# A graph network on one core: SyncE fetches one of 25 gathered columns of every second group row by row

### What does this kernel compute?

```python
def _L0_gnn_ref(x, edge_index, edge_attr, Wl, bl, Wn, bn):
    src, dst = edge_index
    e_proj = edge_attr @ Wl + bl
    msg = jax.nn.relu(x[src] + e_proj)
    agg = jax.ops.segment_sum(msg, dst, num_segments=x.shape[0])
    return (x + agg) @ Wn + bn

def _gat(x, src, dst, ea, W, a_s, a_d, a_e, We, b):
    h = (x @ W.T).reshape(n, H, C)
    alpha = leaky_relu(a_src[src] + a_dst[dst] + a_edge, 0.2)
    amax = segment_max(alpha, dst, num_segments=n)
    ex = jnp.exp(alpha - amax[dst])
    den = segment_sum(ex, dst, num_segments=n)
    alpha = ex / den[dst]
    out = segment_sum(alpha[:, :, None] * h[src], dst, num_segments=n)
    return out.reshape(n, H * C) + b
...
h = jnp.maximum(_layernorm(x), 0.0)
x = x + _L0_gnn_ref(h, ...)
h = jnp.maximum(_layernorm(x), 0.0)
out = relu(_bn(_gat(h, ..., W1, ...), gamma, beta))
out = _bn(_gat(out, ..., W2, ...), gamma, beta)
return x + relu(out + h)
```

### What was edited?

In groups 0, 2, 4, ... of a pass, except the last one, GpSimd gathers 24 columns. The 25th column is fetched by SyncE: it loads the 128 indices of that column into one partition of `row_idx`, reads them into registers 32 at a time, and issues one DMA per row, 128 in all, with the source address from the register. Half of these are issued in the step of SyncE's loop that belongs to the even group and half in the next step, one round (four groups) ahead of their use. Gathered rows have four buffers in place of two, in all three passes. The loops of the engines go over four groups in place of two, ScalarE waits for a store just before it writes that buffer again, the one-hot counts of the message pass end after 60 groups plus five in a row, and setup's semaphores are freed behind a barrier.

```diff
...
@@ -14,6 +14,10 @@
 PAIRS = GROUPS // 2
 QUADS = GROUPS // 4
 AHEAD = 4
+FEW = G - 1
+ROWS = P // 2
+LOADS = 32
+QHALF = QUADS // 2
 NP, NJ = 125, 100
 HC = C + 1
 ACC = H * HC
...
@@ -158,20 +157,43 @@
     with eng.Fori(0, QUADS) as i:
         for q in range(AHEAD):
             body(q, 4 * i + q, i)
-    body(0, 4 * QUADS, QUADS)
-
-
-def run_halves(eng, first, between, second, close=None):
-
-    for start, end, body in ((0, HALF, first), (HALF, PAIRS, second)):
+    body(0, 4 * QUADS, QUADS, last=True)
+
+
+def run_halves(eng, first, between, second):
+
+    for start, end, body in ((0, QHALF, first), (QHALF, QUADS, second)):
         with eng.Fori(start, end) as i:
-            for k in range(2):
-                body(k, 2 * i + k, i)
-            if close is not None:
-                close(i)
+            for q in range(AHEAD):
+                body(q, 4 * i + q, i)
         if start == 0:
             between()
-    second(0, 2 * PAIRS, PAIRS)
+    second(0, 4 * QUADS, QUADS, last=True)
+
+
+def alone(q):
+
+    return q % 2 == 0
+
+
+def tiles_of(q, last):
+
+    return G if last or not alone(q) else FEW
+
+
+def tiles_before(q, i, last):
+
+    return i * tiles_of(q, False) + tiles_of(q, last)
+
+
+def fetch_rows(nc, m, sp, rows, table, a, lo, done):
+
+    for start in range(lo, lo + ROWS, LOADS):
+        _, nodes = nc.values_load_multi_w_load_instructions(
+            m.row_idx[0:1, a, start:start + LOADS], engines=[mybir.EngineType.SP], min_val=0, max_val=N - 1,
+            skip_runtime_bounds_check_because="they are numbers of nodes")
+        for e, node in enumerate(nodes):
+            sp.dma_start(rows[start + e:start + e + 1, FEW, :], table[bass.ds(node, 1), :]).then_inc(done, 16)
 
 
 def layer_norm(nc, dve, x, y, sq, stat, cols, std_wanted, std_ready, nth):
...
@@ -624,8 +654,13 @@
             def load_idx(q, g):
                 sp.dma_start(m.idx[:, q, :], src_v[:, bass.ds(g * G, G)]).then_inc(m.idx_in[q], 16)
 
+            def load_row_idx(a, g):
+                sp.dma_start(m.row_idx[:, a, :], row_v[bass.ds(g * G + FEW, 1), :], allow_slow_non_contiguous=True).then_inc(m.row_idx_in[a], 16)
+
             for q in range(AHEAD):
                 load_idx(q, q)
+            for a in range(2):
+                load_row_idx(a, 2 * a)
             sp.dma_start(dst_all, dst_v).then_inc(dst_in, 16)
             sp.dma_start(ew_all, m.edge_w.rearrange("(p f) -> p f", p=P)).then_inc(ew_in, 16)
 
...
@@ -643,12 +678,30 @@
                     sp.sem_inc(m.turn, 1)
                     load_attr(q % 2, 4 * i + q + 2)
 
+                def more_rows(q, i):
+                    a = q // 2
+                    if alone(q):
+                        sp.wait_ge(m.row_idx_in[a], 16 * (i + 1))
+                        sp.sem_inc(m.turn, 1)
+                    fetch_rows(nc, m, sp, rows_g[2 * a], m.relu_table, a, 0 if alone(q) else ROWS, rows_in[a])
+
                 for k in range(2):
                     load_attr(k, k)
-                with sp.Fori(0, QUADS - 1) as i:
+                for q in range(AHEAD):
+                    more_rows(q, 0)
+                for a in range(2):
+                    load_row_idx(a, 4 + 2 * a)
+                with sp.Fori(0, QUADS - 2) as i:
                     for q in range(AHEAD):
                         more_idx(q, i)
                         more_attr(q, i)
+                        more_rows(q, i + 1)
+                        if not alone(q):
+                            load_row_idx(q // 2, 4 * i + q + 7)
+                for q in range(AHEAD):
+                    more_idx(q, QUADS - 2)
+                    more_attr(q, QUADS - 2)
+                    more_rows(q, QUADS - 1)
                 more_idx(0, QUADS - 1)
                 for q in range(3):
                     more_attr(q, QUADS - 1)
@@ -664,14 +717,13 @@
             nc.gpsimd.iota(m.chunk_tmp[:, 5, :].bitcast(I32), pattern=[[1, LO]], base=0, channel_multiplier=0).then_inc(lanes_ready, 1)
 
 
-            def body(q, g, i):
-                k = q % 2
+            def body(q, g, i, last=False):
                 pool.wait_ge(m.idx_in[q], 16 * (i + 1))
-                pool.wait_ge(projected, READY + 2 * (4 * i + q) - 2)
+                pool.wait_ge(projected, 2 * (4 * i + q) + 2)
                 pool.sem_inc(m.turn, 1)
-                for t in range(G):
-                    pool.indirect_dma_start(rows_g[k][:, t, :], None, m.relu_table,
-                                            bass.IndirectOffsetOnAxis(m.idx[:, q, t:t + 1], 0)).then_inc(gathered[k], 16)
+                for t in range(tiles_of(q, last)):
+                    pool.indirect_dma_start(rows_g[q][:, t, :], None, m.relu_table,
+                                            bass.IndirectOffsetOnAxis(m.idx[:, q, t:t + 1], 0)).then_inc(gathered[q], 16)
 
             def between():
 
...
@@ -700,20 +752,23 @@
                 zero = m.one_hot[:, slot, 0, :]
                 nc.tensor.matmul(ps_count, zero[:, 0:HI], zero[:, HI:HI + LO], start=(slot == 0), stop=False).then_inc(counted, 1)
 
-            def project(k, g, n):
-
-                pe.wait_ge(attr_in[k], 16 * (n + 1))
+            def project(q, g, i, last=False):
+
+                k = q % 2
+                pe.wait_ge(attr_in[k], 16 * (2 * i + q // 2 + 1))
                 for half, (lo, hi) in enumerate(SPLIT):
                     pe.wait_ge(relued, 2 * g + half + 1)
                     for t in range(lo, hi):
                         nc.tensor.matmul(proj[:, (t - lo) * D:(t - lo + 1) * D], attr[k][:, t, :], m.w_edge[:, :],
                                          start=(t - lo) % BANK == 0, stop=False)
                     if half == 0:
-                        pe.wait_ge(gathered[k], 16 * G * (n + 1))
+                        pe.wait_ge(gathered[q], 16 * tiles_before(q, i, last))
+                        if alone(q) and not last:
+                            pe.wait_ge(rows_in[q // 2], 16 * P * (i + 1))
                     for t in range(lo, hi, BANK):
                         end = min(t + BANK, hi)
                         last_one = nc.tensor.matmul(proj[:, (t - lo) * D:(end - lo) * D], m.ident[:, :],
-                                                    rows_g[k][:, t:end, :].rearrange("p g c -> p (g c)"),
+                                                    rows_g[q][:, t:end, :].rearrange("p g c -> p (g c)"),
                                                     start=False, stop=True)
                     last_one.then_inc(projected, 1)
 
...
@@ -748,14 +805,10 @@
                     nc.scalar.activation(terms[:, :, 1 + lo:1 + hi],
                                          proj[:, 0:(hi - lo) * D].rearrange("p (g c) -> p c g", c=D), ACT.Relu).then_inc(relued, 1)
                 act.wait_ge(scanned, g + 2)
+                act.wait_ge(stored[k], 16 * (2 * i + q // 2 + 1))
                 nc.scalar.activation(rows_out[k], sums[k][:, :, 1:W].rearrange("p c g -> p g c"), ACT.Copy).then_inc(rows_ready, 1)
                 act.wait_ge(rows_ready, g + 1)
                 act.dma_start(out_v[:, bass.ds(g * G, G), :], rows_out[k]).then_inc(stored[k], 16)
-
-            def close(i):
-
-                for k in range(2):
-                    act.wait_ge(stored[k], 16 * (i + 1))
 
             def between():
 
...
@@ -1182,38 +1242,60 @@
                 sp.dma_start(adst_in[k], adst_v[:, bass.ds(g * G, G), :]).then_inc(inputs_in[k], 16)
                 sp.dma_start(weight_in[k], w_v[:, bass.ds(g * G, G)]).then_inc(inputs_in[k], 16)
 
+            def load_row_idx(a, g):
+                sp.dma_start(m.row_idx[:, a, :], row_v[bass.ds(g * G + FEW, 1), :], allow_slow_non_contiguous=True).then_inc(m.row_idx_in[a], 16)
+
             def more_idx(q, i):
-                sp.wait_ge(gathered[q % 2], 16 * G * (2 * i + q // 2 + 1))
+                sp.wait_ge(gathered[q], 16 * tiles_before(q, i, False))
                 sp.sem_inc(m.turn, 1)
                 load_idx(q, 4 * i + q + AHEAD)
 
             def more_inputs(q, i):
-                sp.wait_ge(used[q % 2], 2 * i + q // 2 + 2)
+                sp.wait_ge(used[q % 2], 2 * i + q // 2 + 3)
                 sp.sem_inc(m.turn, 1)
                 load_inputs(q % 2, 4 * i + q + 2)
+
+            def more_rows(q, i):
+                a = q // 2
+                if alone(q):
+                    sp.wait_ge(m.row_idx_in[a], 16 * (i + 1 + (layer + 1) * QUADS))
+                    sp.sem_inc(m.turn, 1)
+                fetch_rows(nc, m, sp, rows_g[2 * a], m.att_table, a, 0 if alone(q) else ROWS, rows_in[a])
 
             for q in range(AHEAD):
                 load_idx(q, q)
             for k in range(2):
                 load_inputs(k, k)
-            with sp.Fori(0, QUADS - 1) as i:
+            for a in range(2):
+                load_row_idx(a, 2 * a)
+            for q in range(AHEAD):
+                more_rows(q, 0)
+            for a in range(2):
+                load_row_idx(a, 4 + 2 * a)
```

(95 more changed lines are left out.)

### What does the profiler show before the change?

How to read it: one execution, slowest core, us unless ns; L and a number is a source line. 1 busy time by engine, 2 the same in 40 slices (tenths; PEclk the granted TensorE clock), 3 DMA queues, 4 the chain that set the end, 5 groups by cost and what they waited for, 6 DMA issues and landing times. The chain is left out here.

```text
span 12904.1 us, 53633 instructions
## 1 busy us (share of the span) xinstructions
PE 2267.2 (18%) x11505; PEld 1752.2 (14%) x11505; DVE 4066.7 (32%) x4414; ACT 2572.2 (20%) x2494; POOL 9549.8 (74%) x9891
## 2 busy tenths in 40 slices
PE   3555555444444200000000000030000000000001
PEld 2444444333333100000000000020000000000000
DVE  5455452111112233333333333323333333333333
ACT  1221222221221122222222222102222222222220
POOL 5777777777777777777777777667777777777775
PEclk7666665555555555555555555555555555555555
DMA  4333333333331122222222222212222222222221
GB/s 125 78 82 78 77 83 78 78 83 78 78 83 45 35 61 61 61 63 60 61 63 60 61 63 61 60 21 58 63 60 60 61 63 61 61 63 60 60 61 45
DMA packets 521761, 842.44 MB, mean 65 GB/s; under 512 B 304969, under 2 KB 308773, under 8 KB 512994
## 3 DMA queue, kind: packets, MB, share of 16 engines
q0 software_dynamic: 321088, 345.00, 13.2%
q10 hardware_dynamic: 59874, 339.77, 6.5%
q1 hardware_dynamic: 140762, 157.27, 5.3%
HBM read 487.01 MB, written 358.56 MB: 66 GB/s over the span
## 5 line engine op out<-in xcount | busy, mean ns | idle before, releaser
L1215 POOL DMA_INDIRECT work<-att_table,idx x6250 | 5928.6, 949 | 1915.9 <-issue 1904.1
L673 POOL DMA_INDIRECT work<-relu_table,idx x3125 | 2956.1, 946 | 961.4 <-issue 952.0
L1286 DVE TENSOR_TENSOR work<-work 128x100 f32<-128x100 f32 x250 | 82.9, 332 | 4700.8 <-DMA work<-att_table,idx 4700.8
L1376 PE MATMUL psum<-ident,chunk_tmp 128*68 128x128 f32 x2 | 0.9, 426 | 8061.5 <-DVEq L1436 8061.5
L843 DVE TENSOR_TENSOR_SCAN work<-work,psum 128x1664 f32<-128x1664 f32 x125 | 452.5, 3620 | 2627.8 <-ACT psum L748 2627.8
L1376 PEld LDWEIGHTS psum<-ident,chunk_tmp 128*68 128x68 f32 x2 | 0.3, 132 | 8061.9 <-DVEq L1436 8061.9
L709 PE MATMUL psum<-w_edge,stream 65*128 65x64 f32 x6250 | 1057.4, 346 | 172.2 <-ACT psum L748 172.2
L709 PEld LDWEIGHTS psum<-w_edge,stream 65*128 65x128 f32 x6250 | 1018.2, 258 | 332.7 <-ACT psum L748 331.1
L715 PE MATMUL psum<-work,ident 128*128 128x512 f32 x1000 | 745.2, 901 | 1750.5 <-DMA work<-relu_table,idx 1750.5
L1301 DVE TENSOR_TENSOR_SCAN work<-work,psum 128x1768 f32<-128x1768 f32 x250 | 959.1, 3837 | 22.7
L1298 DVE TENSOR_TENSOR psum<-work,psum 128x1700 f32<-128x1700 f32 x250 | 799.2, 3197 | 430.5 <-ACT work L1234 430.5
(11 more groups left out here) (216 smaller groups left out, 2904.6 us busy)
## 6 DMA issues: line engine op xcount, KB each, us to landing
edge_rows<-work ACTq DMA_DIRECT2D x250, 900.0 KB, 3.7
stream<-in_edge_attr SPq DMA_DIRECT2D x125, 800.0 KB
edge_sums<-work ACTq DMA_DIRECT2D x125, 800.0 KB, 3.4
work<-att_table,idx POOLq DMA_INDIRECT x6250, 2.4
work<-relu_table,idx POOLq DMA_INDIRECT x3125
work<-adst_edges SPq DMA_DIRECT2D x250, 50.0 KB, 1.8
att_table<-work SPq DMA_DIRECT2D x10, 703.1 KB
work<-att_table SPq DMA_DIRECT2D x2, 3515.6 KB
```

Source lines behind the costliest of these rows:

```text
L673: pool.indirect_dma_start(rows_g[k][:, t, :], None, m.relu_table, bass.IndirectOffsetOnAxis(m.idx[:, q, t:t + 1], 0)).then_inc(gathered[k] ...
L1215: pool.indirect_dma_start(rows_g[k][:, t, :], None, m.att_table, bass.IndirectOffsetOnAxis(m.idx[:, q, t:t + 1], 0)).then_inc(gathered[k], 16)
```

### How long did it take before?

| | |
|---|---|
| time, median of 3 | 12902.23 us (12899.79 to 12903.97) |
| the profiled execution: time, span | 12905.96 us, 12904.1 us |
| busy: POOL | 9549.8 us (74%) |
| busy: DVE | 4066.7 us (32%) |
| busy: ACT | 2572.2 us (20%) |
| busy: PE | 2267.2 us (18%) |
| software DMA queue q0 | 321088 packets, 13.2% of 16 engines |
| the two hardware DMA queues, q10 and q1 | 59874 and 140762 packets, 6.5% and 5.3% |

### What happened to the run time?

New time over old: 1.1034, so slower.

| | before | after |
|---|---|---|
| time, median | 12902.42 us | 14235.93 us |
| ratio | | 1.1034, 95% interval 1.1018 to 1.105 |
| profiled execution, span | 12904.1 us | 14230.6 us |
| POOL busy | 9549.8 us (74%) | 9351.5 us (66%) |

The change costs 1334 us, against a forecast of 218 us gained.

What follows compares the result with a forecast made beforehand. The prediction took GpSimd's gathers to set the pace in the edge passes. From 12902 us it took 233 for 186 gathers and added 15 for the three passes' starts and ends: 12684 us, range 12650 to 13400.

Steps and rivals of the forecast that it cites:

- What a gather of GpSimd is worth: Edge passes: each gather costs GpSimd 1.255 us, all on the path, so 186 fewer save 233 us.
- Four buffers bring little: Edge passes: four buffers for gathered rows give little, since GpSimd does not wait for a buffer; no size given.
- The time of a row: SyncE's loop: a one-row transfer takes 0.43 us from one start to the next.
- The 0.69 us issue of ScalarE from setup: Setup: one issue took 0.69 us, so 0.55 us for a row on SyncE was not far off.
- The sum: SyncE, per pair of groups: 61.5 us less 3.0 for seven other issues leaves 0.457 us per row; 0.43 fits.
- rival: SyncE becomes the limit: 0.55 us per row with register reads, 73.4 us a pair, 14890 us; chance of slower 0.39.

### Why was the prediction wrong?

**The main cause.** SyncE became the engine that sets the pace. Its instructions for a round of four groups, 256 rows, take 139.6 us, while GpSimd needs 122.4 to 122.9 us for its 98 gathers (measured in the two runs where SyncE had time to spare) and needed 125.2 us for 100 before. SyncE does its work in order, so the index load that GpSimd needs stands behind 64 row issues; GpSimd waited 1675 us for indices in 363 places, and less the gaps that these replace (111 us) and the 186 gathers taken out (233 us) this is 1331 of the 1334 us lost. With half of the rows, and so half of the reads, the kernel took 12673.28 us; with all rows but the registers read only once in a pass, 12673.51 us; with all rows, fresh addresses and no reads, 12719.92 us; with the registers read 16 at a time in place of 32, 14486.3 us (one run). SyncE's own work in a round was 76 to 78, 98 to 101, 122 to 125 and 142 to 143 us in these four. Up to the 122.4 to 122.9 us of GpSimd it cost nothing; beyond that the time followed it.

**What a gather of GpSimd is worth: right.** The forecast gain for the 186 gathers taken out was 233 us. Where SyncE was fast enough (half of the rows, or registers read once) the kernel was 227 us faster than the one before beside it.

**Four buffers bring little: right.** With them alone, and all gathers on GpSimd, the kernel took 12908.89 us, ratio 1.0007 (0.9998 to 1.0017).

**The time of a row: right in sum.** The prediction took 0.43 us from the spacing of SyncE's loads. Measured were 108.4/256 = 0.42 us: an issue of 0.24 on average, two register instructions of 0.037 and 0.029, the rest gaps. The 0.69 us issue of ScalarE from setup, which it feared, did not return: the median issue of a row was 0.23 us.

**The term that was missing: this step failed.** The sum said that a pair of groups leaves 0.457 us per row after SyncE's other seven issues, and that 0.43 fits. It put nothing in for reading 128 values into registers, four reads of 2.1 us in a pair, and nothing for the loop itself. A pair's 54.2 us of rows (half of 108.4), 8.4 us of reads, and 7.2 us of other issues, the branch and longer gaps where 3.0 were counted make 69.8 us against the 61.3 us of GpSimd's 49 gathers. Even with no row dearer than foreseen, it was over by 8.5 us a pair, and 186 pairs make 1581 us, close to the 1564 us that the waits for indices added. The reads are the larger part: with all rows and address instructions but without the reads, SyncE's round was 125.0 us in the last pass and the kernel took 12719.92 us. The prediction knew of the reads, but only in its rival, where they stood for a dearer row; at (69.8 - 3.0)/128 that row is 0.52 us, near the rival's 0.55. The rival's 14890 us was the nearer forecast, in part by luck: it leaned on the 0.69 us issue, which played no part.

**The trace before bounded the missing term from below.** The trace of the kernel before has one such read, of a single value, right ahead of the passes:

```profile
L1560 SPq TENSOR_LOAD <-unordered x1: 472/472/472, 83.3 to 83.3; - x1
```

Four reads at that lower bound are 1.9 us for a pair, and the slack of the sum was 58.5 - 128 x 0.43 = 3.5 us. So this line alone did not foretell the loss, but it used up more than half of the slack before the other 31 values of each read and the loop's branch were counted. That little slack beside a term of unknown size did not support the chance of 0.58 on faster. The Trainium skill, "DMA: Bandwidth & Descriptors", section "Latency and other measured facts", gives about 600 ns as the floor of a tensor load. The traces differ: 0.47 us for one value, and the measurement decides. With 32 values a read took 2.12 us, 3.5 times that floor.

**The loop's own stall.** After the branch at the end of a round of four groups SyncE stood for 2.5 us (3.5 us in the message pass), another term that the sum left out. The stall comes with the long loop body, as the runs show (instructions of SyncE from branch to branch; the queue that loads instructions is q14):

| | instructions in a round | after the branch | q14 |
|---|---|---|---|
| kernel before | 40 to 47 | 0.1 to 0.2 us | 0.20 MB |
| four buffers alone | 48 to 55 | 0.1 us | 0.23 MB |
| half of the rows | 437 to 443 | 2.5 us | 4.36 MB |
| kernel after | 825 to 831 | 2.5 to 3.5 us | 6.41 MB |

With half of the rows SyncE had time to spare, so there the stall cost nothing. The Trainium skill, "Runtime: NRT & Kernel Launch", section "Instruction fetch mechanics", says that a taken branch to a place outside the two buffered pages forces a fetch before work goes on. The stall and the queue's bytes agree with it; that the fetch is what fills the stall is not shown, only that both come with the long body.

### What carries over to other kernels?

Before work is moved to an idle queue, add up everything that this queue executes for a round (issues, register instructions, gaps, reads of values, the loop's branch), and set it against the round of the engine that sets the pace. An in-order queue that also carries the loads that the pacing engine needs has no room for overload: below the threshold the extra work was free (12673 us with half of the rows), above it the excess came out in the time (250 us more for 2.7 us more of reads in each of 93 rounds, one run). If the slack is a few per cent and a term is unpriced, look for a line of the trace that prices that term first, or move so much less that it doesn't matter.

### What did the runs show of the hardware?

- A read of n values from on-chip memory into SyncE's registers took 0.47 us for 1, 1.23 us for 16 and 2.12 us for 32: some 0.34 us fixed and 0.056 us a value between the last two. No other instruction of that queue ran in this time.
- A one-row DMA of 256 or 288 bytes held SyncE for 0.23 us, a load of 128 partitions x 25 values for 0.37 us, one of 128 single values for 0.59 us; with its address instructions a row came every 0.41 us in the median.
- After the branch at the end of a round SyncE stood for 0.1 to 0.2 us where the body had 40 to 55 of its instructions, and for 2.5 us or more where it had 437 or more.
- 23,808 one-row transfers beside the gathers left a gather's own time at 945 to 946 ns; it was 946 to 949 ns before.
